# Two attention layers and an MLP: cross products issued singly, and one causal mask moved from TensorE to VectorE

### Which function is being tuned?

```python
def _attn(q, k, v, causal):
    s = jnp.einsum('blhd,bmhd->bhlm', q, k)
    if causal:
        Lq, Lk = (s.shape[2], s.shape[3])
        mask = jnp.tril(jnp.ones((Lq, Lk), dtype=bool))
        s = jnp.where(mask, s, -jnp.inf)
    p = jax.nn.softmax(s, axis=-1)
    return jnp.einsum('bhlm,bmhd->blhd', p, v)
...
h = _ln(x, ln1_g, ln1_b)
q = (h @ sa_wq + sa_bq).reshape(Bx, Lx, H, HD) * scale
...
a = _attn(q, k, v, causal=True).reshape(Bx, Lx, E)
x = x + (a @ sa_wo + sa_bo)
h = _ln(x, ln2_g, ln2_b)
...
a = _attn(q, k, v, causal=False).reshape(Bx, Lx, E)
x = x + (a @ ca_wo + ca_bo)
h = _ln(x, ln3_g, ln3_b)
return x + (jax.nn.gelu(h @ fc1_w + fc1_b) @ fc2_w + fc2_b)
```

### What does the change do?

M products go singly to four places of a step (three in two steps of three) from step 12 to 30, instead of in pairs at two places from step 13; place 0 lies before the scores of kt 0, place 2 after the key turn of task s + 3, place 3 after the values of kt 1. The turns of cross-attention's keys and queries move by -1 or +2 steps. The second key tile's mask is no longer added on TensorE; after the exponential VectorE takes the minimum with a tile that holds 0 where the mask forbids and a huge number elsewhere. At the layer's start the weights get a semaphore of their own, the first sequence is normalized before the other statistics, and the bias of the output is added later.

```diff
-    for s in range(13, 31):
-        for place in range(2 if s < 27 else 1):
-            RUN_M[s, place] = 2 * len(RUN_M)
+    for s in range(12, 31):
+        for place in range(4 if s % 3 == 0 else 3):
+            RUN_M[s, place] = len(RUN_M)
...
-        return [] if n is None else [(n // 32, n % 32), (n // 32, n % 32 + 1)]
+        return [] if n is None else [(n // 32, n % 32)]
...
-        RING += [("M", c, m) for c, m in run_products(s, 0)]
+        RING += [("M", c, m) for place in range(2) for c, m in run_products(s, place)]
         if 0 <= s + 2 < SA:
             RING += [("m", s + 2, 2), ("m", s + 2, 3)]
         if s >= 1:
             RING.append(("O", s - 1))
         if s + 3 < SA:
             RING.append(("k", s + 3))
+        RING += [("M", c, m) for c, m in run_products(s, 2)]
...
-        RING += [("M", c, m) for c, m in run_products(s, 1)]
+        RING += [("M", c, m) for c, m in run_products(s, 3)]
...
-                sp.dma_start(wqkv[:, i * D:(i + 1) * D], sa["w"][i]).then_inc(s_in, 16)
+                sp.dma_start(wqkv[:, i * D:(i + 1) * D], sa["w"][i]).then_inc(w_in, 16)
...
                 if b == 0:
-                    pe.wait_ge(s_in, S_LOADS)
+                    pe.wait_ge(w_in, W_LOADS)
...
-                for hp in range(2):
-                    w = 512 if kt == 0 else LQ
-                    last = nc.tensor.matmul(to[:, hp * 512:hp * 512 + w].rearrange("p (v q) -> p v q", v=2)[:, :, 0:P], identb[:],
+                for hp in range(2 if kt == 0 else 0):
+                    last = nc.tensor.matmul(to[:, hp * 512:(hp + 1) * 512].rearrange("p (v q) -> p v q", v=2)[:, :, 0:P], identb[:],
                                             maskk[:].rearrange("p (v q) -> p v q", v=2), start=False, stop=True)
...
+                if kt == 1:
+                    pe.wait_ge(masked, t + 1)
...
                 if s >= 0:
                     self_values(s, 0)
+                for c, m in run_products(s, 0):
+                    maxima_products(c, [m])
                 if 0 <= s + 1 < SA:
                     self_scores(s + 1, 0)
...
-                for c, m in run_products(s, 1):
-                    maxima_products(c, [m])
                 if s >= 0:
                     self_values(s, 1)
+                for c, m in run_products(s, 3):
+                    maxima_products(c, [m])
...
+            def mask_second(t):
+                i = unit(t, 1)
+                dve.wait_ge(ex, i + 1)
+                dve.wait_ge(kept, 1)
+                p = pT[:, i % 3, 0:2 * LQ].rearrange("p (j q) -> p j q", j=HG)
+                nc.vector.tensor_tensor(p, p, keep[:].unsqueeze(1).broadcast_to([P, HG, P]), ALU.min).then_inc(masked, 1)
...
             nc.vector.memset(eps_c[:], eps)
+            nc.vector.tensor_scalar(keep[:], maskk[:, 0:P], -1.0, -NEG, ALU.is_ge, ALU.mult).then_inc(kept, 1)
             statistics(0, [0], st1, ag1)
-            statistics(0, range(1, B), st1, ag1)
             inverse(0, 0, 1, sd1, 1, rs1)
-            dve.wait_ge(s_in, S_LOADS)
-            normed(0, 0, xhs, "X", rs1, 1, xn1, biased1)
+            normed(0, 0, xhs, "X", rs1, 1, xn1)
+            statistics(0, range(1, B), st1, ag1)
             inverse(0, 1, B, sd1, 2, rs1)
-            for qt in range(QT):
-                self_biases(0, qt)
-            normed(0, 1, xhs, "X", rs1, 2, xn1, biased1)
-            for qt in range(QT):
-                self_biases(1, qt)
+            normed(0, 1, xhs, "X", rs1, 2, xn1)
+            dve.wait_ge(s_in, S_LOADS)
+            for b in range(2):
+                for qt in range(QT):
+                    self_biases(b, qt)
+            for b in range(2):
+                output_bias(0, b, xn1, biased1)
...
                 if 0 <= s + 2 < SA:
                     self_maxima(s + 2, (2, 3))
+                if s >= 0:
+                    mask_second(s)
                 if s >= 1:
                     normalize(s - 1)
+                for c, m in run_products(s, 2):
+                    maxima(c, [m])
```

More of the change, by code:

```diff
@@ L784, in layer1_attentions @@
     RUN_X, RUN_Y = 8, 9
-    RUN_TURN = {8: ("K", 0, 0), 9: ("K", 0, 1), 10: ("K", 0, 2), 11: ("K", 0, 3), 12: ("Q", 0),
+    RUN_TURN = {7: ("K", 0, 0), 8: ("K", 0, 1), 9: ("K", 0, 2), 10: ("K", 0, 3), 11: ("Q", 0),
                 13: ("K", 1, 0), 14: ("K", 1, 1), 15: ("K", 1, 2), 16: ("K", 1, 3), 17: ("Q", 1),
-                20: ("K", 2, 0), 21: ("K", 2, 1), 22: ("K", 2, 2), 23: ("K", 2, 3), 24: ("Q", 2)}
+                22: ("K", 2, 0), 23: ("K", 2, 1), 24: ("K", 2, 2), 25: ("K", 2, 3), 26: ("Q", 2)}
     RUN_M = {}
-    for s in range(13, 31):
-        for place in range(2 if s < 27 else 1):
-            RUN_M[s, place] = 2 * len(RUN_M)
+    for s in range(12, 31):
+        for place in range(4 if s % 3 == 0 else 3):
+            RUN_M[s, place] = len(RUN_M)
     def run_products(s, place):
         n = RUN_M.get((s, place))
-        return [] if n is None else [(n // 32, n % 32), (n // 32, n % 32 + 1)]
+        return [] if n is None else [(n // 32, n % 32)]
     def ends_batch(T):
@@ L881, in layer1_attentions @@
         parity = sb("parity", [P, 2])
+        keep = sb("keep", [P, P])
         stats, mv = sb("stats", [P, B * QT, 6]), sb("mv", [P, 2, B * QT, 2])
@@ L914, in layer1_attentions @@
         pO = ctx.enter_context(nc.psum_tensor("la_pO", [P, 512], F32))
-        s_in, c_in, kv_free = sem("s_in"), sem("c_in"), sem("kv_free")
+        w_in, s_in, c_in, kv_free = sem("w_in"), sem("s_in"), sem("c_in"), sem("kv_free")
         kv_in = [sem(f"kv_in{i}") for i in range(2)]
@@ L924, in layer1_attentions @@
         st_mm, ex, pv, o_ev, rd = sem("st_mm"), sem("ex"), sem("pv"), sem("o_ev"), sem("rd")
-        S_LOADS, C_LOADS = 16 * 11, 16 * 7
+        kept, masked = sem("kept"), sem("masked")
+        W_LOADS, S_LOADS, C_LOADS = 16 * 5, 16 * 6, 16 * 7
         block = ctx.enter_context(nc.Block())
@@ L946, in _ @@
             for i in range(3):
-                sp.dma_start(wqkv[:, i * D:(i + 1) * D], sa["w"][i]).then_inc(s_in, 16)
-            column(gcol[:, 0:1], sa["g"], s_in)
-            column(bcol[:, 0:1], sa["beta"], s_in)
+                sp.dma_start(wqkv[:, i * D:(i + 1) * D], sa["w"][i]).then_inc(w_in, 16)
+            column(gcol[:, 0:1], sa["g"], w_in)
+            column(bcol[:, 0:1], sa["beta"], w_in)
             for i in range(3):
@@ L1224, in self_scores @@
                     else:
-                        nc.tensor.matmul(to[:, at:at + LQ].rearrange("p (v q) -> p v q", v=2), k, QSs[half_rows(hp), t % 2, :, P:LQ],
-                                         start=True, stop=False)
-                for hp in range(2):
-                    w = 512 if kt == 0 else LQ
-                    last = nc.tensor.matmul(to[:, hp * 512:hp * 512 + w].rearrange("p (v q) -> p v q", v=2)[:, :, 0:P], identb[:],
+                        last = nc.tensor.matmul(to[:, at:at + LQ].rearrange("p (v q) -> p v q", v=2), k, QSs[half_rows(hp), t % 2, :, P:LQ],
+                                                start=True, stop=True)
+                for hp in range(2 if kt == 0 else 0):
+                    last = nc.tensor.matmul(to[:, hp * 512:(hp + 1) * 512].rearrange("p (v q) -> p v q", v=2)[:, :, 0:P], identb[:],
                                             maskk[:].rearrange("p (v q) -> p v q", v=2), start=False, stop=True)
@@ L1250, in self_values @@
                     pe.wait_ge(vs_ready, t // G1 + 1)
+                if kt == 1:
+                    pe.wait_ge(masked, t + 1)
                 p = values_begin(t, kt)
                 for j in range(HG):
-                    at, w = (j * LQ, LQ) if kt == 0 else (j // 2 * 512 + j % 2 * P, P)
+                    at, w = (j * LQ, LQ) if kt == 0 else (j * P, P)
                     last = nc.tensor.matmul(pO[32 * j:32 * j + 32, LQ - w:LQ], Vs[:, t // G1 % 2, kt, t % G1 * HG + j, :], p[:, at:at + w],
@@ L1303, in _ @@
                     cross_scores(SA, 0)
-                for c, m in run_products(s, 0):
+                for c, m in run_products(s, 1):
                     maxima_products(c, [m])
@@ L1388, in probabilities @@
                 if T < SA and kt == 1:
-                    nc.scalar.activation(pT[:, i % 3, :].rearrange("p (h q) -> p h q", h=2)[:, :, 0:LQ],
+                    nc.scalar.activation(pT[:, i % 3, 0:2 * LQ].rearrange("p (h q) -> p h q", h=2),
                                          st[i % 2][:].rearrange("p (h q) -> p h q", h=2)[:, :, 0:LQ], ACT.Exp).then_inc(ex, 1)
@@ L1430, in _ @@
             act.preload_act_table(ACT.Exp)
-            act.wait_ge(s_in, S_LOADS)
+            act.wait_ge(w_in, W_LOADS)
             for b in range(2):
                 normed_copy("X", hTs, 0, b)
+            act.wait_ge(s_in, S_LOADS)
             for s in range(-3, SA):
@@ L1506, in inverse, with normed @@
                 nc.vector.reciprocal(rstd[:, layer, QT * lo:QT * hi], std[:, layer, QT * lo:QT * hi]).then_inc(rs, 1)
```

(38 more changed lines are left out.)

### What did one profiled run look like?

The page is one execution under the profiler, slowest core; times in us unless marked ns, Lnnn a source line. Parts: engine busy times, 40 slices in busy tenths (PEclk is TensorE's granted clock), DMA queues, the critical chain, the costliest instruction groups (busy, mean ns, idle before and its releaser), DMA issues. The chain is left out here.

```text
span 2498.8 us, 41922 instructions
## 1 busy us (share of the span) xinstructions
PE 2351.9 (94%) x15776; PEld 1447.0 (58%) x15776; DVE 1936.3 (77%) x3175; ACT 1758.0 (70%) x2680; POOL 1221.2 (49%) x602
## 2 busy tenths in 40 slices
PE   5999999999999999999999957888999999999997
PEld 4666766766666666667667634444444444444444
DVE  3888888888888888888888854565678778777862
ACT  3777777777777777777777734655777777777774
POOL 0569678688687696596696774321210211112000
PEclk7999999999999999999999977999999999999998
DMA  3000000000000000000000001000100000000001
GB/s 87 14 1 28 14 1 28 14 1 28 14 11 18 14 28 1 14 28 1 1 28 1 1 35 42 1 1 1 56 29 1 28 28 17 13 29 1 1 1 27
DMA packets 25366, 43.24 MB, mean 17 GB/s; under 512 B 3016, under 2 KB 21968, under 8 KB 23120
## 3 DMA queue, kind: packets, MB, share of 16 engines
q1 hardware_dynamic: 25168, 40.56, 4.7%
HBM read 25.87 MB, written 14.68 MB: 16 GB/s over the span
## 5 line engine op out<-in xcount | busy, mean ns | idle before, releaser
L1548 DVE TENSOR_REDUCE la_mxc<-la_ring 128x1 f32<-128x402 f32 x1024 | 533.5, 570 | 149.2 <-PE la_ring L1207 136.8
L577 ACT ACTIVATE SP<-SP 128x1024 f32<-128x1024 f32 (+1 forms) x448 | 440.4, 1004 | 231.1 <-DVE SP L688 230.4
L1392 ACT ACTIVATE la_pT<-la_st 128x1024 f32<-128x1024 f32 (+1 forms) x448 | 454.0, 1025 | 141.7 <-PE la_st L1237 111.2
L570 ACT COPY SP<-S 128x512 f32<-128x512 f32 (+1 forms) x832 | 467.5, 593 | 99.1 <-PE S L378 62.4
L676 DVE TENSOR_TENSOR mxk<-S,mxk 128x512 f32<-128x512 f32 (+1 forms) x704 | 484.6, 688 | 60.0 <-ACT SP L570 13.7
L688 DVE TENSOR_TENSOR SP<-SP,pM 128x1024 f32<-128x1024 f32 (+1 forms) x448 | 499.7, 1135 | 0.7 <-PE pM L440 0.7
L314 POOL TENSOR_TENSOR acc<-SP 128x2048 f32<-128x2048 f32 x64 | 294.3, 4599 | 336.6 <-ACT SP L577 335.9
L423 PE MATMUL pO<-SP,V 128*64 128x256 f32 (+1 forms) x3328 | 417.0, 388 | 8.3 <-DVE OA L696 8.2
L376 PE MATMUL S<-qh,cTh 128*128 128x512 f32 (+1 forms) x832 | 346.8, 417 | 2.3 <-DVE ql L662 1.4
L318 POOL TENSOR_TENSOR acc<-SP,acc 128x2048 f32<-128x2048 f32 x64 | 293.0, 4578 | 83.0 <-ACT SP L577 81.8
L378 PE MATMUL S<-qh,cTl 128*128 128x512 f32 (+1 forms) x832 | 328.2, 394 | 0.0
(11 more groups left out here) (207 smaller groups left out, 3183.5 us busy)
## 6 DMA issues: line engine op xcount, KB each, us to landing
kv_scratch<-kv SPq DMA_DIRECT2D x8, 1664.0 KB, 5.4
la_kvb<-kv_scratch SPq DMA_DIRECT2D x8, 1664.0 KB, 6.9
ctx_tok<-in_ctx SPq DMA_DIRECT2D x8, 768.0 KB
out<-xs SPq DMA_DIRECT2D x4, 256.0 KB, 2.3
SP<-in_L_xattn_wq SPq DMA_DIRECT2D x1, 512.0 KB, 3.8
SP<-in_L_xattn_wk SPq DMA_DIRECT2D x1, 512.0 KB, 4.8
V<-in_L_xattn_wv SPq DMA_DIRECT2D x1, 512.0 KB, 5.2
wo_sb<-in_L_xattn_wo SPq DMA_DIRECT2D x1, 512.0 KB, 5.3
```

The lines of the kernel that those rows point to most:

```text
L570: nc.scalar.copy(SP[0:w, n % NB, tile_slot(t), :], ring[(KT * n + t) % RING][0:w, :]).then_inc(s_ev, 1)
L577: nc.scalar.activation(tiles, tiles, ACT.Exp).then_inc(ex, 1)
L1392: nc.scalar.activation(pT[0:w, i % 3, :], st[i % 2][0:w, :], ACT.Exp).then_inc(ex, 1)
L1548: nc.vector.reduce_max(mxc[:, c % 2, qt, j, k:k + 1], bank(("M", c, m))[:, 0:CH], AX.X).then_inc(r_dve, 1)
```

### What were the times without the change?

| | |
|---|---|
| time, median of 3 (lowest to highest) | 2499.79 us (2498.83 to 2505.43) |
| profiled execution: its time, its span | 2500.61 us, 2498.8 us |
| busy over the span: PE, DVE, ACT, POOL | 2351.9, 1936.3, 1758.0, 1221.2 us |
| from 1613.64 to 1723.44 (109.80 us, 13 steps that hold M products): PE, DVE, ACT, POOL busy | 91.90, 68.56, 57.30, 22.52 us |
| granted TensorE clock, whole span | 0.975 |

### What happened to the run time?

The edit hardly moved the run time (-0.24%).

The changed kernel took 2494.32 us (median of 8, 2488.93 to 2498.77) against 2499.38 us of the kernel before in the same runs: ratio 0.9976, 95% interval 0.9965 to 0.9987. The change is faster by 5.1 us, clear of the noise, where 13.4 us were forecast; the time lies inside the range. As a share this is 0.24%, so it fell into the case "within 0.3%", to which the prediction gave 0.18. The profiled execution has a span of 2493.5 us against 2498.8 us.

What follows compares the result with a forecast made beforehand. TensorE, in order and mostly busy, was held to lack banks of the three-bank ring that VectorE gives back. Terms 4.4 + 7.4 + 10.0 - 8.4 = 13.4 us less gave 2486 us, range 2474 to 2497.

Steps and rivals of the forecast that it cites:

- within 0.3%: Whole kernel: the case that its time stays within 0.3% of the kernel before; chance 0.18.
- this exchange: Second layer's self-attention steps: mask products off TensorE gain 7.4 us, waits behind VectorE's minimum and added cross products lose 8.4 us.
- The layer's start: Start of the second layer: first normalization runs under the loads, only weights awaited, so rotation starts 4.4 us earlier.
- Two mask products less per step: TensorE in self-attention: dropping two mask products saves 0.23 us in each of 32 steps, 7.4 us.
- The waits for the maxima of paired cross products: TensorE in self-attention: single products placed before the scores remove 10.0 us of these waits, in fourteen.
- the sum: Second layer's self-attention: gains of 4.4, 7.4 and 10.0 us less a loss of 8.4 us, 13.4 us less.
- The price of the minimum: Some 14 steps with an added cross product: projection or key turn waits 0.6 us for normalization's bank, 8.4 us lost.
- The prediction's strongest opposite case: GpSimd slows the minimum; late normalization stalls TensorE 1.5 us in 19 product steps, 28.5 us: 2506 us; slower had chance 0.08.

### Why was the prediction right in direction and wrong in size?

**The main cause of the measured outcome is the minimum on VectorE.** With the mask of the second key tile put back on TensorE and all else of the change kept, the kernel took 2483.5 us, ratio to before 0.9921 (0.9905 to 0.9938); the changed kernel in the same runs took 2495.88 us, 0.9976. The minimum thus takes back 12.4 us, and without it the change would have gained some 20 us. Four variants show that it is the minimum and not the missing mask products: with the minimum, 2495.88 us without and 2494.11 us with TensorE's products; without the minimum, 2484.59 us and 2483.5 us. (The first and the last ran on one chip, the other two on another, beside 2503.3 and 2499.87 us of the kernel before. On the one chip the mask products stand in for the minimum, on the other they go with it, and both times the kernel with the minimum is slower, by 12.4 and 9.5 us, with no execution in common.) The prediction had this exchange at 8.4 us lost for 7.4 us gained, 1.0 us in all.

**The layer's start: right in the trace.** Forecast were 4.4 us from letting the first normalization and projection run under the loads. The stretch from the layer's first instruction to the first step went from 37.8 to 33.8 us. With the old start put back alone it was 37.4 us; the time was then 2499.31 against 2495.88 us, a difference that does not stand clear of the scatter, so by time this term is not shown.

**Two mask products less per step: the step that failed first.** The prediction took 0.23 us from the start of the two products to the next one, times 32, as 7.4 us off the path. Leaving out this mask altogether, with no minimum in its place, took 2484.59 us, and keeping it on TensorE 2483.5 us (each on its own chip): no gain is shown. In the traces the saving is real where no other wait follows (steps 2 and 3: 5.72 and 5.59 us against 5.88 and 5.76). But over steps 1 to 30 it is 2.8 us: TensorE is 5.1 us less busy, not 7.4, and 2.2 us of that came back as waiting. (Step 0 ran at a lower clock in the one trace and took back another 2.3 us.) Time taken from the engine that is busy most was not all time taken from the path.

**The waits for the maxima of paired cross products: right.** Forecast was that single products take away 10.0 us of these waits in fourteen steps. They went from 13.0 us to 2.7 us over the self-attention (1.2 us with TensorE's mask). TensorE's waits for the self-attention's own maxima fell as well, from 7.6 to 2.5 us, a gain that the sum does not have. Steps 13 to 26 went from 118.84 to 106.15 us; part of this is that three of them ran at a lower clock in the trace before (9.54, 9.41 and 9.04 us where their neighbours took about 8.2, some 3.4 us in all) and that ten of their 56 products moved to other steps.

**The price of the minimum: about right in size as waiting, but by luck, since it arose in part elsewhere.** The prediction expected 8.4 us of waiting, 0.6 us in some 14 product steps, because an added cross product moves the projection or a turn into the bank that normalization frees. Such waits came: 4.0 us in eleven product steps, 0.35 to 0.37 us each. The trace has 7.9 us of others beside them. In every fourth step TensorE turns the finished result of a sequence and so needs normalization's output itself: 3.7 us in seven steps. In steps 5, 9 and 10, where no cross product had been added, the next user of the bank waited 2.8 us. The minimum itself was awaited for 1.3 us. The longest, 0.97 and 1.84 us, were in steps 4 and 5, where the minimum took 1.00 and 2.23 us beside GpSimd's work. With the minimum gone and the added products still there, not one of the waits for normalization remained, so all of them need the minimum ahead of it. These 11.9 us are not all added: other waits became shorter, and with the same products on TensorE its idle time over the 31 steps is 6.3 us longer with the minimum than without (21.8 against 15.5 us, no mask products in either), or 7.3 us (20.5 against 13.3 us, with them in both).

**TensorE's clock: the term that the sum lacked.** In the trace of the changed kernel the granted clock was at its lower level, 1.2 GHz, for parts of steps 0-1 and 5 to 7, which took 42.5 us (15.00 + 27.51) against 32.4 us (10.48 + 21.87) before. That this hangs on the two longest minima did not hold: with the mask of tasks 4 and 5 alone back on TensorE, steps 4 to 7 fell from 33.9 to 26.4 us, but steps 8 to 11 rose from 27.4 to 32.1 us at a low clock, and the kernel took 2496.23 us. In every traced run with the minimum in all or most steps the clock fell somewhere outside the step with the table loads of ScalarE and the one after it; in the two traces of the changed kernel without the minimum it fell in no other step, except for the first one in one of them (in the kernel before, with the paired products, it also fell in steps 21, 25 and 26). How the 12.4 us split between waits and clock can be read only roughly: beside the kernel with TensorE's mask alone, the one with mask and minimum has 12.9 us more in its steps, of which 5.9 us are in steps 0, 1 and 8, the ones with a lower clock, and the rest, some 7 us, are in steps at the same clock. The mean clock of every single execution bounds it too. The changed kernel had a median of 0.977, the one with TensorE's mask beside it 0.981; the changed kernel's own executions ran from 2500.93 us at 0.971 to 2491.23 us at 0.980, 1.1 us for each 0.001, so by an estimate some 4 of the 12.4 us went with the clock. But the kernel with both masks and the one with neither had the same median, 0.979, and still lay 9.5 us apart: there the clock does not make the difference, and TensorE's longer idle time and the mask products are what is left. That the minimum lowers the clock is thus not shown.

**The prediction's strongest opposite case** (minima slowed by GpSimd, 1.5 us lost in each of 19 product steps) named the right mechanism, but in those steps the minimum mostly kept to 0.68 us and the waits to 0.35 to 0.51 us.

What stays open: whether the minimum holds the clock down in the first two steps or only chance did. In two kernels that did the same on TensorE up to that point, the clock rose at 1524 us in one and was still low at 1530 us in the other. The Trainium skill (TensorE: Matmul & The Clock Gate, Part 1: The HAM clock gate) says of the warm-up "it's run-variable"; these two traces, of two kernels alike up to there, agree. Whether the minimum would be free behind normalization was not tried.

### What carries over to other kernels?

Before moving work off the busiest engine, look at what stands behind the place where it goes: 0.68 us on VectorE ahead of the instruction that frees a bank and feeds the next turn cost more than the two products on TensorE were worth: with the products back in its place the kernel was 12.4 us faster. List everything that waits for that instruction, its readers as well as the next user of its bank, in the steps without the other change too. Ask of a saving whether the next instruction could have started earlier, and test it by leaving the work out altogether: here that showed no gain in time. Before a clock that is low in one trace is made a cause, compare the mean clock of all executions of both kernels: here two kernels 9.5 us apart had the same one.

### What did the hardware show?

- A minimum of 128x512 floats with two SBUF inputs took 0.68 us in most steps and 2.23 us beside GpSimd's subtraction of 128x832; in another execution, after the subtraction had ended, the same one took 0.68 us.
- Where the low clock fell differed from one execution of the same kernel to the next: two traces of the changed kernel had steps 5 to 7 at 27.5 and 23.9 us and step 13 at 8.80 and 12.07 us.
- The clock stayed at 0.50 through 2-us windows in which TensorE was shown busy for the whole 2.00 us, and in another kernel, with the same work up to there, it rose to 0.98.
